# The y gather in half tiles, two convolution groups as diagonal matmuls, and normalization moved from VectorE to ScalarE

**Profile.** One profiled execution on the slowest core, in us unless ns is written; L12 is line 12 of the kernel. 1 busy time (PEld: TensorE's weight loads), 2 busy tenths in 40 slices (PEclk: granted clock), 3 DMA queues, 4 the chain that ended last, 5 costly groups with the idle time before them and its releaser, 6 DMA issues. The chain is left out here.

```text
span 1606.4 us, 19967 instructions
## 1 busy us (share of the span) xinstructions
PE 1199.7 (75%) x5440; PEld 984.0 (61%) x5440; DVE 1403.3 (87%) x2268; ACT 914.9 (57%) x2324; POOL 779.3 (49%) x411
## 2 busy tenths in 40 slices
PE   2463959595959595959595959595959596888886
PEld 1342748484847484748474847484847485777775
DVE  3589999999989898899899988999999866999995
ACT  2866565656565656565656565656555412566653
POOL 0045546464545454546464545454555551455553
PEclk8775878787978797979697979796979798999997
DMA  2233131314141313131314131314140334344410
GB/s 88 43 84 67 60 80 60 80 60 93 48 94 47 93 46 94 47 88 51 94 47 93 46 94 47 92 47 93 40 100 21 93 117 171 125 155 158 139 59 27
DMA packets 80245, 127.71 MB, mean 79 GB/s; under 512 B 22160, under 2 KB 44304, under 8 KB 80144
## 3 DMA queue, kind: packets, MB, share of 16 engines
q1 hardware_dynamic: 80144, 126.67, 29.3%
HBM read 71.04 MB, written 29.62 MB: 63 GB/s over the span
## 5 line engine op out<-in xcount | busy, mean ns | idle before, releaser
L313 POOL TENSOR_TENSOR sb_decay<-sb_decay,sb_c_ring 128x1024 f32<-128x1024 f32 x254 | 594.1, 2355 | 589.5 <-DVE sb_inj L904 589.5
L917 DVE TENSOR_TENSOR_SCAN sb_decay<-sb_decay,dbx 128x1024 f32<-128x1024 f32 x256 | 571.5, 2274 | 13.7
L604 PE MATMUL p_y<-sb_decay,sb_ident 128*128 128x256 f32 x1920 | 463.8, 401 | 10.5 <-ACT sb_yo L422 10.5
L440 ACT ACTIVATE sb_decay<-sb_dt,sb_a_neg 128x256 f32<-128x256 f32 x1024 | 426.7, 495 | 0.0
L604 PEld LDWEIGHTS p_y<-sb_decay,sb_ident 128*128 128x128 f32 x1920 | 381.6, 201 | 73.2 <-ACT sb_yo L422 13.5
L540 PE MATMUL dbx<-sb_bd,sb_stack 48*128 48x256 f32 x1024 | 193.8, 326 | 240.1 <-DVE sb_decay L917 229.0
L540 PEld LDWEIGHTS dbx<-sb_bd,sb_stack 48*128 48x128 f32 x1024 | 150.7, 210 | 288.2 <-DVE sb_decay L917 255.3
L449 ACT ACTIVATE sb_sq<-sb_decay 128x64 f32<-128x64 f32 x256 | 78.6, 307 | 395.0 <-DVE sb_decay L917 393.5
L809 DVE TENSOR_SCALAR sb_decay<-sb_decay 128x1280 f32<-128x1280 f32 (+1 forms) x192 | 175.5, 914 | 27.6 <-ACT sb_decay L440 19.9
L553 PE MATMUL p_a<-sb_xconv,sb_w_dt 128*128 128x256 f32 x256 | 93.9, 530 | 72.8 <-DVE sb_xconv L754 72.8
L553 PEld LDWEIGHTS p_a<-sb_xconv,sb_w_dt 128*128 128x128 f32 x256 | 64.5, 264 | 91.1 <-DVE sb_xconv L754 39.0
(11 more groups left out here) (123 smaller groups left out, 1655.7 us busy)
## 6 DMA issues: line engine op xcount, KB each, us to landing
sb_c_ring<-c_d SPq DMA_DIRECT2D x128, 256.0 KB, 4.1
sb_stack<-sb_stage_hi SPq DMA_DIRECT2D x128, 66.0 KB, 2.5
sb_stack<-sb_stage_lo SPq DMA_DIRECT2D x128, 66.0 KB, 2.4
xc_d<-sb_xconv SPq DMA_DIRECT2D x16, 512.0 KB, 2.6
sb_stack<-sb_stage_hi SPq DMA_DIRECT2D x128, 64.0 KB, 2.3
y_d<-sb_yo SPq DMA_DIRECT2D x16, 512.0 KB, 3.0
sb_decay<-xc_d SPq DMA_DIRECT2D x16, 512.0 KB, 3.6
sb_decay<-y_d SPq DMA_DIRECT2D x16, 512.0 KB, 5.1
```

The source lines that it names most:

```text
L313: pl.tensor_tensor(h, h, cc, ALU.mult).then_inc(s_p, 1)
L440: ins = sc.activation(decay[1 - par][:, :, :, m * CH:(m + 1) * CH], dt[:, e, :].rearrange("p (b c t) -> p b c t", b=B, t=CH), ACT.Exp, sca ...
L604: ins = te.matmul(p_y[:, 0:B * T], ident[:, :], decay[1 - par][:, :, :, m * CH:(m + 1) * CH], start=(n == 0), stop=(n == N - 1))
L917: v.tensor_tensor_scan(hh, hh, dbx[:, b, :], 0.0, ALU.mult, ALU.add).then_inc(s_scan, 1)
```

**Starting point.**

| | before |
|---|---|
| time, median of 3 runs | 1606.7 us (1604.78 to 1608.71) |
| the profiled execution: time, span | 1608.31 us, 1606.4 us |
| PE, DVE, ACT, POOL busy, whole span | 75%, 87%, 57%, 49% |
| 400 to 1200 us (first stage): PE, DVE, ACT, POOL busy | 613.33, 727.21, 480.87, 415.21 of 800 us; granted clock 0.83 |
| 1440 to 1540 us (second stage): the same | 89.22, 98.52, 60.48, 53.20 of 100 us; granted clock 1.00 |

**Computes.**

```python
x = x + attn(_layernorm(x));  x = x + ffn(_layernorm(x))
# attn
xn = layernorm(x, in_norm_alpha, in_norm_bias)
x_in, z = jnp.split(xn @ in_proj_w.T + in_proj_b, 2, axis=-1)
xc = conv1d(x_in, conv_w, taps=4, per channel) + conv_b
x_conv = silu(xc)
Bm, Cm = jnp.split(x_conv @ x_proj_w.T + x_proj_b, 2, axis=-1)
delta = clip(softplus(x_conv @ dt_proj_w.T + dt_proj_b), 1e-4, 10)
h = exp(clip(delta * A, -10, 0)) * h + delta * Bm * x_conv   # every 16th step: norm of h bounded to 10
y = einsum('bn,ben->be', Cm, h) + D_param * x_conv
out = layernorm(x + (y * silu(z)) @ out_proj_w.T + out_proj_b, norm_alpha, norm_bias)
# ffn: sigmoid(xr @ W_r) * (square(relu(xk @ W_k)) @ W_v), xr and xk mixed with the step before
```

**Patch.** The sum for y is made in two halves of a tile (chunks 0 to 3, chunks 4 to 7), each matmul 128 columns wide instead of 256, the first from chunk 6 of the tile's own scan and the second at the start of the next tile; PART and the order of the dt projections follow. The convolution of channel groups 0 and 1 becomes eight matmuls with diagonal taps, moved out of PSUM by VectorE together with bias and lower bound. Both normalizations of a tile go to ScalarE, the second with statistics derived from the first; the split of B goes to GpSimd, and bd is kept in two buffers instead of four. In the second stage the normalizations go to ScalarE as well, GpSimd keeps the output bias and beta, and VectorE multiplies by alpha and adds the residuals; TensorE's order changes.

```diff
-    PART = (0, 5, 10, 16, 22, 27, 29, 32, 42, 48, 54, 60, 64)
+    PART = (0, 6, 12, 18, 25, 31, 37, 43, 49, 52, 55, 60, 64)
...
+                need(pool, s_dbx, SLOTS * tile + 4 * (k - 2) + 4)
...
-                pl.tensor_tensor(bd[:, k, :, :, :].rearrange("p b n t -> p (b n) t"), m, v, ALU.mult).then_inc(s_bd, 1)
+                pl.tensor_tensor(bd[:, k % 2, :, :, :].rearrange("p b n t -> p (b n) t"), m, v, ALU.mult).then_inc(s_bd, 1)
...
+            def split_b(f2):
...
+                pool.wait_ge(s_bc, 2 * (f2 + 1))
+                pl.tensor_tensor(b_tok[:, :, :], raw, bias, ALU.add).then_inc(s_bsplit, 1)
+                need(pool, s_stack[3], 128 * f2)
+                for hi in hi_lo:
+                    pl.tensor_tensor(hi, raw, bias, ALU.add).then_inc(s_bsplit, 1)
+                pool.wait_ge(s_bsplit, 3 * (f2 + 1))
+                pl.tensor_tensor(b_lo[:, :].rearrange("p (b n) -> p b n", b=B), b_tok[:, :, :], hi_lo[0], ALU.subtract).then_inc(s_ul, 1)
...
+            pl.tensor_tensor(taps[:, :, :], ident[:, :].rearrange("p (o m) -> p o m", o=1).broadcast_to([P, 2 * KC, P]),
+                             conv_w[:, 0:2, :].rearrange("p e (k o) -> p (e k) o", o=1).broadcast_to([P, 2 * KC, P]), ALU.mult).then_inc(s_taps, 1)
...
+                def norm1(f1):
+                    act.wait_ge(s_rec, 4 * f1 + 1)
+                    for b in range(B):
+                        sc.activation(xt[:, b, :], xt[:, b, :], ACT.Identity, bias=rstd[:, 3, b:b + 1], scale=rstd[:, 0, b:b + 1]).then_inc(s_xn1, 1)
...
+                def norm2():
...
+                    for b in range(B):
+                        sc.activation(xn2[:, b, :], xt[:, b, :], ACT.Copy, scale=rstd[:, 2, b:b + 1]).then_inc(s_xn2, 1)
...
-                    for e in range(EG):
+                    for e in (2, 3):
...
+                def move_y(tile, half, groups):
...
+                        need(act, s_yo_st, 16 * tile)
+                    sc.activation(yo[:, 0:groups, :].rearrange("p e (b c t) -> p e b c t", b=B, c=NCH)[:, :, :, 4 * half:4 * half + 4, :].rearrange("p e b c t -> p e b (c t)"),
+                                  p_y[:, 0:groups * 128].rearrange("p (e b n) -> p e b n", e=groups, b=B), ACT.Copy).then_inc(s_y, 1)
...
+                        move_y(i - 1, 0, EG)
+                    if old and c == 2:
+                        move_y(i - 1, 1, EG)
                     if final and c == 7:
...
-                    if c == 7 and soon:
-                        sigmoid(2)
+                            sigmoid(2)
...
+                    if c == 7 and inside(i, 3):
+                        norm1(i + 3)
...
+                def conv():
...
+                    pe.wait_ge(s_xin, EG * (f1 + 1))
+                    for e in range(2):
+                        for tap in range(KC):
+                            ins = te.matmul(p_b[:, e * 256:(e + 1) * 256], taps[:, e * KC + tap, :], xin[:, e, :, tap:tap + T],
+                                            start=(tap == 0), stop=(tap == KC - 1))
+                    ins.then_inc(s_conv_ps, 1)
...
+                def gather_y(tile, q, half, e, end=EG - 1):
...
+                        pe.wait_ge(s_p, SLOTS * tile + SLOTS // 2)
...
+                        pe.wait_ge(s_p, SLOTS * (tile + 1))
...
                         m = e * N + n
                         ins = te.matmul(p_y[:, e * 128:(e + 1) * 128], ident[:, :],
...
+                                        decay[q][:, :, 4 * half:4 * half + 4, m * CH:(m + 1) * CH], start=(n == 0), stop=(n == N - 1))
+                    if half == 1 or e == end:
                         ins.then_inc(s_y_ps, 1)
...
+                    if c == 0:
                         if old:
-                            gather_y(0, 0, N)
+                            gather_y(i - 1, 1 - par, 0, 3)
+                        if now:
...
+                    if c == 1 and old:
+                        gather_y(i - 1, 1 - par, 1, 0)
+                        gather_y(i - 1, 1 - par, 1, 1)
...
+                            gather_y(i - 1, 1 - par, 1, 2)
+                            gather_y(i - 1, 1 - par, 1, 3)
...
+                    if c == 3 and now:
+                        dt_proj(2)
+                        dt_proj(3)
...
+                        if soon:
+                            conv()
+                    if final:
+                        if c in (5, 6):
+                            gather_y(i, par, 0, 2 * c - 10)
+                            gather_y(i, par, 0, 2 * c - 9)
+                    elif inside(i, 0):
+                        if c == 6:
+                            gather_y(i, par, 0, 0)
+                        if c == 7:
+                            gather_y(i, par, 0, 1)
+                            gather_y(i, par, 0, 2)
...
+                        v.bn_stats(stats[:, b, :], xt[:, b, :]).then_inc(s_stats, 1)
...
-                def norm1(f1):
...
-                    dve.wait_ge(s_var, 4 * f1 + 2)
-                    for b in range(B):
-                        v.tensor_scalar(xt[:, b, :], xt[:, b, :], mv[:, 0, b, 0:1], rstd[:, 0, b:b + 1],
-                                        ALU.subtract, ALU.mult).then_inc(s_xn1, 1)
...
-                def norm2_stats(f1):
...
-                        dve.wait_ge(s_xn1, 2 * f1 + b + 1)
-                        v.bn_stats(stats[:, 1, b, :], xt[:, b, :]).then_inc(s_stats, 1)
...
-                def norm2():
...
+                def factors(f1):
                     dve.wait_ge(s_std, 2 * f1 + 2)
+                    v.scalar_tensor_tensor(out=rstd[:, 3, :], in0=mv[:, :, 0], scalar=-1.0, in1=rstd[:, 0, :],
+                                           op0=ALU.mult, op1=ALU.mult).then_inc(s_rec, 1)
+                    v.tensor_tensor(rstd[:, 1, :], rstd[:, 1, :], rstd[:, 0, :], ALU.mult).then_inc(s_rec, 1)
...
-                    for b in range(B):
-                        v.tensor_scalar(xn2[:, b, :], xt[:, b, :], mv[:, 1, b, 0:1], rstd[:, 2, b:b + 1],
-                                        ALU.subtract, ALU.mult).then_inc(s_xn2, 1)
-                def conv(half):
...
+                def move_conv():
...
+                    dve.wait_ge(s_conv_ps, f1 + 1)
+                    for e in range(2):
+                        v.tensor_scalar(xconv[:, e, :], p_b[:, e * 256:(e + 1) * 256], conv_b[:, e:e + 1], LOW,
+                                        ALU.add, ALU.max).then_inc(s_conv, 1)
...
+                def conv():
                     for k in range(1, KC):
-                        for e in (2 * half, 2 * half + 1):
+                        for e in (2, 3):
                             tap = (H - k)
...
-                    v.tensor_scalar(xconv[:, :, :], xconv[:, :, :], LOW, None, ALU.max).then_inc(s_conv, 1)
...
+                    v.tensor_scalar(xconv[:, 2:4, :], xconv[:, 2:4, :], LOW, None, ALU.max).then_inc(s_conv, 1)
...
-                def split_b(k):
...
-                        norm2_stats(i + 3)
-                        dve.wait_ge(s_stats, 4 * (i + 3) + 4)
...
                 def rest(c):
-                    if soon and c == 1:
-                        norm2()
...
                         if c == 2:
+                            clip(f2, 1 - par, 0)
+                        if c == 3:
                             move_dt(2)
                             move_dt(3)
-                            clip(f2, 1 - par, 0)
...
+                        if c == 4:
                             bound_dt(2)
...
-                    if soon and c in (5, 6):
-                        conv(c - 5)
+                    if soon and c == 5:
+                        move_conv()
+                    if soon and c == 6:
+                        conv()
                     if soon and c == 6:
                         conv_end()
                     if later and c == 6:
-                        norm1(i + 3)
+                        factors(i + 3)
...
-            def make_x2(u):
...
-                pl.tensor_tensor(n, n, ab, ALU.mult).then_inc(s_x2, 1)
-                pool.wait_ge(s_x2, 3 * u + 1)
-                pl.tensor_tensor(n, n, bb, ALU.add).then_inc(s_x2, 1)
...
+            def add_beta(u):
...
-                pl.tensor_tensor(xr0[u % 4], xr0[u % 4], n, ALU.add).then_inc(s_x2, 1)
-            def make_out(u):
...
-                pl.tensor_tensor(r, r, xr0[u % 4], ALU.add).then_inc(s_out, 1)
+                pl.tensor_tensor(xr0[u % 4], xr0[u % 4], bb, ALU.add).then_inc(s_xb, 1)
             for j in range(-3, NT + 1):
                 if has(j + 2):
+                    need(pool, s_mv2, 2 * (j + 1))
                     add_out_b(j + 2)
-                if has(j + 1):
-                    make_x2(j + 1)
-                if has(j - 1):
-                    make_out(j - 1)
+                if has(j + 2):
+                    need(pool, s_mix, 4 * (j + 1))
+                    add_beta(j + 2)
...
+            def norm2(u):
...
+                for b in range(B):
```

(113 more changed lines are left out.)

163 lines of the change are left out of this document (56 added, 107 removed).

**Predicted.** VectorE was taken to bound the first stage: 4.4 to 5.4 us less a tile, 70 to 86 us over 16 tiles, with the second stage between 15 us lost and 20 gained, gave 1522 us, range 1488 to 1558.

**After the run.** New time over old: 1.0096, so slower.

The changed kernel takes 1622.03 us (median; 1621.16 to 1624.11), the kernel before 1606.92 us beside it: ratio 1.0096, 95% interval 1.0079 to 1.0114. It is slower by 1%.

A forecast was written before the change was run, and what follows sets the result against it.

The forecast's parts named there:

- its middle terms: Whole kernel: first stage 70 to 86 us less over 16 tiles; second stage between 15 us lost and 20 gained.
- What leaves VectorE (4.4 to 5.4 us a tile): First stage: convolution steps, normalizing and statistics passes leave, two PSUM moves come; net 4.4 to 5.4 us a tile.
- Waits only in small pieces, so work taken off VectorE comes off the tile: First stage: VectorE, busy 727 of 800 us, sets the end, so its removed work shortens the tile of about 79 us.
- TensorE, an engine with slack: First stage: narrower gather matmuls and eight tap matmuls add about 5 us a tile, which TensorE's slack absorbs.
- The gather's share of it: TensorE, first stage: twice the gather matmuls at half width cost some 1.6 us more a tile.
- its own two prices: TensorE's gather at full clock: 24 passes of 256 columns filled 5.00 us, 43 passes of 128 took 4.72.
- Gathering in the last chunks should keep the granted clock up: TensorE, first stage: gathering y in a tile's last two chunks should hold up the clock where it now falls; no size.
- The second stage (15 lost to 20 gained): Second stage: fewer GpSimd and normalizing passes against three added VectorE operations and mixing behind ScalarE; 15 us lost to 20 gained.
- GpSimd's interference: Second stage: xk steps take 1.43 us beside GpSimd's passes, equal xr steps 0.55; fewer passes may return 1.8 us a tile.
- The way to the other side: TensorE's denser first four chunks and normalization through ScalarE make VectorE wait 6 us more a tile; about 1620 us; slower 0.05.

**Why the prediction was wrong.**

The forecast was 1522 us, 1488 to 1558, faster (its middle terms add up to about 1526); measured were 1622.03 against 1606.92 us. The main cause of the outcome: the 4.6 us a tile that left VectorE came back as waiting for the dbx products, 5.6 us a tile where it had been 0.6, in chunks 1 and 2, because two channel groups of the half tile gather, 64 passes that take 8.9 to 9.9 us in chunk 1, stand between those products in TensorE's queue. With those groups set one to a chunk, and the same matmuls, the kernel took 1559.67 us. What turned a level result into a slower one is the jump back of the hardware loop, which stalled VectorE 13.5 us longer in all than before; with the loop written out in both kernels they lie 3.7 us apart and not 15.1.

- **What leaves VectorE (4.4 to 5.4 us a tile): right.** Busy time in tiles 5 to 12 fell from 582.15 to 545.12 us, 4.6 us a tile. The prices held: 475 ns for a move out of PSUM, 473 for a convolution step.
- **"Waits only in small pieces, so work taken off VectorE comes off the tile": this step failed.** It held for the engine as it then was; whether the others deliver each piece in time after the change was not worked out. Chunks 5 to 7 shortened by 5.3 us, chunk 1 grew from 9.25 to 12.05 and chunk 2 from 8.22 to 8.93.
- **"TensorE, an engine with slack": the failed argument behind it.** The slack was taken over the whole tile (613 of 800 us busy). The extra was priced at about 5 us a tile and came out at 5.8 (490.86 to 537.51 us in eight tiles). The gather's share of it was put at 1.6 us; by its own two prices it is 1.4, and at the 116 ns that a pass took at the full clock in the changed kernel it is about 3, by estimate. But the sum is not what decided: TensorE took its work in program order, and the dbx products began as the gather ended. What counts is its work between two dbx products against VectorE's chunk: 1.2 us of products, 2.20 us of waiting for the PSUM copy and 9.55 us of gather make 13.0 us in chunk 1 of one tile, a chunk that takes VectorE 8.04 us where the groups are spread. Copying y ahead of the softplus took 18 of the 56 us of this wait away (1599.79 us), spreading the groups 48 of them (1559.67 us).
- **"Gathering in the last chunks should keep the granted clock up": right on average, 0.83 to 0.87, and no help where it mattered.** TensorE still idles ahead of the gather in chunk 1, 2.2 to 2.8 us in each steady tile, and in one of them the first 20 passes ran at 1.2 GHz: 212 ns each instead of 116. With y copied earlier, the same 64 passes took 7.41 us in tiles where they ran wholly at the full clock and 9.04 at a granted 0.81, and VectorE's wait in chunk 1 was 1.01 against 2.63 us.
- **The second stage (15 lost to 20 gained): inside the range.** It is 1.7 us longer from the last scan to the end. GpSimd's interference went as read (the token mix's xk steps 1432 to 482 ns), and VectorE's busy time fell from 98.5 to 85.3 of 100 us, but the period only from 14.28 to 14.18 us: mixing waits 1.64 us a tile for a copy that stands behind ScalarE's normalization. With that copy first the period was 13.70 and the wait stood before the sigmoid instead: as the waits read, VectorE and ScalarE, with its two table loads of 1.28 us, hold each other in a ring.
- **The way to the other side, TensorE's first chunks and ScalarE's normalization costing 6 us a tile, about 1620 us: this is near what came,** with TensorE's chunk as the cause; in the first stage no wait for the normalization shows among VectorE's, and its waits for ScalarE in 820 us fell in all, from 26 to 21 us. That the time fits so well is partly luck: without the jumps, which this rival did not have, the same waits left the change level (1596.03 against 1592.31 us). It was given a chance of 0.05, though a part of it could have been summed beforehand: 64 passes of 110 ns are 7.0 us even at the full clock, with eight dbx passes of 0.19 us 8.5 us, in a chunk of 8.7 to 9.25 us from which two normalizing passes, 0.8 us, were being taken. That leaves no slack, and up to 1 us of waiting in a chunk; the late copy and the lower clock, about 1.6 us each, were not to be had from these prices.
- **Not in the forecast: the jump back.** Four chunks 7 that end with a jump were longer than the others by 6.6 us in all before and by 20.1 after. Written out, without jumps, the two kernels took 1592.31 and 1596.03 us, with tiles of 78.5 us in both. The trace shows instruction packets at the jump (five in 636 to 646 us, none in the same place one tile later). The Trainium skill, Runtime: NRT & Kernel Launch, section "Instruction fetch mechanics", says that a taken branch to code outside the window held on chip must fetch it by DMA before it goes on; the packets and the end of the stall without a jump agree. Why the stall grew with this change stays open. The kernel before shows four such packets at its jump with a third of the stall, so their number does not explain it. Nor is fetching in itself the stall: written out, the changed kernel fetched 63 instruction packets in 820 us against 52 with the loop, and its chunks 7 took 9.6 us. What differs around the jump is that 1.36 MB move in 10 us after and 0.78 before, as seven transfers into sb_stack are issued there against one; whether they delay the fetch was not tried.

Also against my second theory: putting only the y gather of before back, with all moved work kept, gave 1592.82 us, where I had expected 1530 to 1570. The odd tiles of the loop, most of them right behind a jump, took 79.1 us, where I had expected 74 to 76; a tile away from the jumps took 76.4 (before 78.8, changed 79.0). So the whole form keeps about half of the gain, and neither form of the gather is to blame as such. The freed time has to find its way past several neighbours, each with its own order; the half form with its groups spread (74.4 us) is the only arrangement tried here that gave nearly all of it back.

**What to carry to other kernels.**

When work is taken off the engine that sets the end, recompute for each piece of its schedule what every in-order engine must do between two results that it waits for, at the clock that it will have there; a free quarter over the whole tile says nothing of one chunk. Put batches that nobody waits for in portions between the results that somebody waits for. And look at the loop's turn in the trace before judging a difference of 1%: here 11.4 of the 15.1 us went when the loop was written out.

**What the runs showed of the hardware that was not expected.**

- The hardware loop's jump back cost VectorE 1.5 to 1.8 us each before and 4.5 to 5.6 us after (chunk 7 with a jump less one without), and the odd tiles of the loop, most of them right behind a jump, were another 1.0 to 1.5 us longer than written out.
- A half wide pass costs a little more than half: 110 to 116 ns for 128 columns against 208 for 256 at the full clock. For the 256 passes a tile that gather y, an estimate from these figures is 28 to 30 us against 27 before.
- The granted clock moved a single chunk: the same 64 passes took 7.41 us at 1.00 and 9.04 at 0.81 in one execution, with TensorE idle about 1 us ahead of them in both.
